# Pairs of blocks in three slots, VectorE steps cut into pieces and a token-major softmax normalisation in a four-layer transformer kernel

## The edit

Four things change together. An exponential takes two blocks, in three slots of two banks, and the ring has 16 blocks, so that a unit never wraps; TensorE runs up to three ticks ahead. The long steps on VectorE (statistics, routing, the second normalisation) and GpSimd's splitting are cut into pieces that stand in the order by themselves, and the order keeps account of how long VectorE and GpSimd are taken. The softmax denominators are no longer spread by a matmul and inverted for 512 columns: a run's result is transposed to tokens on partitions, the reciprocal is taken of the denominators alone, the scaled result is collected for all heads and transposed back in a new step E, and the output projection uses one dense weight. The normalisation ahead of the causal layer moves from VectorE to ScalarE. The diff, cut to its core:

```diff
-EXPB = 3
-RING = 15
+EXPB = (2, 2, 2)
+SLOTS = (3, 3, 3)
+RINGS = (16, 16, 16)
-OSLOTS = 3
+OSLOTS = 2
...
-HOLD = {"D": 18, "F": 12}
+PARTS = {"Q": 4, "R": 5, "Y2": 6, "Y3": 4, "S": 3}
+ROUTE_PARTS = (5, 11)
+def spread_of(step):
+    kind = step[0]
+    dve = {"N": 7, "P1": 4, "P2": 4, "P3": 4, "P4": 4, "F": 5, "D": 6, "E": 4, "W": 4, "Q": 5, "R": 5, "Y2": 5, "Y3": 5,
+           "L": 2, "G": 5, "B": 4, "T": 4, "Y1": 4}
+    pool = {"S": 11 if step[1] < 2 else 22, "VG": 7}
...
 def background():
...
-            if ready(after) and not (on_pe and bank[0] > now):
+            late = any(length and t > now + 5 for length, t in zip(apart, free))
+            if not late and ready(after) and not (on_pe and bank[0] > now):
                 emit(step)
...
+                for k, length in enumerate(apart):
+                    free[k] = max(free[k], now) + length
...
-            now += 5
+            now += 4
...
 # GpSimd: masks
-                            if lo < hi:
-                                area = PR[:, lo:hi, col:col + P]
+                        area = PR[:, first:first + QH, col:col + P]
...
 # ScalarE
+                if kind == "N" and step[1] == 2:
+                    c = step[2]
+                    act.wait_ge(shifted, c + 1)
+                    act.wait_ge(emptied, BANK["P1", *CHAINS[COUNT[step] - 2]])
+                    for q in range(CT):
+                        t = c * CT + q
+                        last = act.activation(XN[:, q, :], X[:, t, :], ACT.Identity,
+                                              bias=SHIFT[:, t:t + 1], scale=RSTD[0][:, t:t + 1])
+                    last.then_inc(xn_set, 1)
...
 # TensorE
-                    if g0 <= t + 2 < g1:
-                        scores(t + 2)
+                    if g0 <= t + ahead < g1:
+                        scores(t + ahead)
...
                 if kind == "D":
...
-                    pe.matmul(PS[:, BG, :], SEL[TB.runs[r][0]][:, :], OSB[r % OSLOTS][:, :],
-                              start=True, stop=True).then_inc(filled, 1)
+                    transposes(lambda k: OSB[r % OSLOTS][:, k * P:(k + 1) * P]).then_inc(filled, 1)
+                if kind == "E":
...
+                    for k in range(CT):
+                        last = pe.transpose(PS[0:M, BG, k * P:(k + 1) * P], AO[:, k, 0:M], w["ident"][:, :])
+                    last.then_inc(filled, 1)
                 if kind == "W":
...
-                            for g, r in enumerate(mine):
...
+                            last = pe.matmul(PS[:, BG, k * P:(k + 1) * P], AT[0:M, k * P:(k + 1) * P], w[f"wo{a}"][0:M, :],
+                                             start=True, stop=True)
...
 # VectorE
+            def go_on(key, work, final):
+                work = running.pop(key, work)
+                rest = next(work, "ended")
...
+                if not final:
+                    running[key] = work
...
                 if kind == "D":
...
-                    v.reciprocal(RCP[:, :], PS[:, BG, :]).then_inc(emptied, 1)
-                    v.wait_ge(emptied, BANK[step])
-                    v.tensor_tensor(o, o, RCP[:, :], ALU.mult).then_inc(normal, 1)
+                    step_done(v.reciprocal(RC[:, :, 0:n], res[:, :, :, L.hd]))
...
+                    v.tensor_tensor(dst, res[:, :, :, 0:L.hd],
+                                    RC[:, :, 0:n].unsqueeze(3).broadcast_to([P, CT, n, L.hd]), ALU.mult)\
+                     .then_inc(normal, 1)
...
+                if kind == "E":
...
+                    v.tensor_copy(AT[0:M, :], PS[0:M, BG, :]).then_inc(emptied, 1)
...
                 if kind == "R":
-                    statistics(1, c, lambda q: Y[:, q, :])
-                    normalise(1, c, Y, lambda q: Y[:, q, :]).then_inc(y_set, 1)
...
+                    if k < 4:
+                        go_on(step[0:3], statistics(1, c, lambda q: Y[:, q, :]), k == 3)
+                    else:
+                        normalise(1, c, Y, lambda q: Y[:, q, :]).then_inc(y_set, 1)
```

More of the change, by code:

```diff
@@ L101, in __init__ @@
                         for pieces in L.run_units(half, range(g * L.pair, (g + 1) * L.pair)):
-                            u = len(self.units)
-                            self.units.append((a, b, half, pieces, len(self.runs), len(self.blocks)))
-                            self.blocks += [(u, h) for h in range(QH)]
+                            blocks += [(len(self.units), h) for h in range(QH)]
+                            self.units.append((a, b, half, pieces, len(self.runs)))
                         self.runs.append((a, b, half, g, start, len(self.units)))
[L106 to L109, removed]
+            for k in range(0, len(blocks), EXPB[a]):
+                for n, (u, h) in enumerate(blocks[k:k + EXPB[a]]):
+                    if h == 0:
+                        self.at.append((at + k + n) % RINGS[a])
+                    if h == QH - 1:
+                        self.exp_of.append(len(self.exps))
+                self.exps.append((a, at + k, blocks[k:k + EXPB[a]]))
+            at += -(-len(blocks) // EXPB[a]) * EXPB[a]
+            self.end_exp.append(len(self.exps))
+        where = {blk: e for e, (a, at, blocks) in enumerate(self.exps) for blk in blocks}
+        for u, (a, b, half, pieces, run) in enumerate(self.units):
             for j, *_ in pieces:
@@ L118, in __init__ @@
         self.value_end = {}
-        for u, (a, b, half, pieces, run, at) in enumerate(self.units):
+        for u, (a, b, half, pieces, run) in enumerate(self.units):
             for j, *_ in pieces:
@@ L123, in __init__ @@
         self.diagonal_of = {u: k for k, u in enumerate(self.diagonals)}
[L125 to L129, removed]
     def products_at(self, p, t):
@@ L135, in products_at, with units_before @@
             return []
-        return [self.blocks[k][0] for k in self.exp_blocks(t - LAGS[p]) if self.blocks[k][1] == QH - 1]
+        return [u for u, h in self.exps[t - LAGS[p]][2] if h == QH - 1]
+    def units_before(self, e):
+        a, at, blocks = self.exps[e]
+        final = at + len(blocks) - 1 - RINGS[a]
+        while e >= 0:
+            if self.exps[e][0] == 2 != a or self.exps[e][0] != 2 == a:
+                return 0
+            if self.exps[e][1] <= final:
+                blocks = self.exps[e][2]
+                return blocks[min(final - self.exps[e][1], len(blocks) - 1)][0] + 1
+            e -= 1
+        return 0
 TB = Tables()
@@ L161, in order, with parts @@
     before = {k: CHAINS[n - 1] for n, k in enumerate(CHAINS) if n}
+    def parts(kind, a, c):
+        for k in range(1, PARTS[kind]):
+            add((kind, a, c, k), ((kind, a, c, k - 1), 0))
     def chain(a, c):
@@ L184, in order @@
         chain(a, c)
-    for n, (key, first, final, at) in enumerate(TB.loads):
+    for n, (key, first, final, u) in enumerate(TB.loads):
         a, b, half, j = key
-        after = [(("S", a, 2 * b), 8), (("S", a, 2 * b + 1), 8)]
+        after = [(("S", a, 2 * b, 2), 8), (("S", a, 2 * b + 1, 2), 8)]
         if n >= KQSLOTS:
@@ L255, in order @@
         g0, g1 = PHASES[p]
-        for t in range(g0 - 2, g1 + LAGS[p]):
+        ahead = SLOTS[2 * p]
+        for t in range(g0 - ahead, g1 + LAGS[p]):
             after = []
-            if g0 <= t + 2 < g1:
-                for k in TB.exp_blocks(t + 2):
-                    a, b, half, pieces, run, _ = TB.units[TB.blocks[k][0]]
+            if g0 <= t + ahead < g1:
+                for u, h in TB.exps[t + ahead][2]:
+                    a, b, half, pieces, run = TB.units[u]
                     after += [(("F", a, b), 10)] + [(("LD", a, b, half, piece[0]), 12) for piece in pieces]
             for u in TB.products_at(p, t):
-                a, b, half, pieces, run, _ = TB.units[u]
+                a, b, half, pieces, run = TB.units[u]
                 after += [(("VG", a, b, piece[0]), 0) for piece in pieces]
                 if run >= OSLOTS:
-                    ra, rc = TB.runs[run - OSLOTS][0], 2 * TB.runs[run - OSLOTS][1] + TB.runs[run - OSLOTS][2]
-                    after.append((("W", ra, rc), 0))
+                    after.append((("D", run - OSLOTS), 0))
             until(after)
             emit(("tick", p, t))
-            if g0 <= t + 2 < g1:
-                at["scores", t + 2] = now
+            if g0 <= t + ahead < g1:
+                at["scores", t + ahead] = now
             for u in TB.products_at(p, t):
@@ L275, in order @@
                     at["EV", TB.units[u][4]] = now
+                    free[0] = max(free[0], now) + 3
+            free[1] = max(free[1], now) + sum(3 for u in TB.products_at(p, t + 1) if u in TB.diagonal_of)
             background()
-            now += 5
+            now += 4
         for i in range(-LOOK, NT[m] * CHUNKS):
@@ L282, in order @@
                 after = [(("W", 1, c) if m == 0 else ("P1", 3, c), 8), (("T", m, c), 6)]
+            if i >= 2 * NT[m] and i % NT[m] == 0:
+                after.append((("Y0", m, i // NT[m] - 2), 0))
```

(44 more changed lines are left out.)

300 lines of the change are left out of this document (169 added, 131 removed).

## The computation

```python
x = L0_attn_x                                           # (4, 1024, 128)
x = x + _layernorm(_L0_attn_ref(_layernorm(x), ...))    # 16 heads of 4 over the left half of the channels
x = x + _layernorm(_L0_ffn_ref(_layernorm(x), ...))     # 16 heads of 4, biased, then 8 experts, 2 chosen, Gelu
x = x + _layernorm(_L1_attn_ref(_layernorm(x), ...))    # 16 heads of 8, causal within 1024 tokens
x = x + _layernorm(_L1_ffn_ref(_layernorm(x), ...))     # 16 experts, 4 chosen in 2 of 4 groups, Silu gate, shared experts
# attention in all three layers
scores = einsum('bhqd,bhkd->bhqk', q, k) * scale
out = einsum('bhqk,bhkd->bhqd', softmax(scores, -1), v) @ Wo
# experts: every expert is computed for every token, and weighted
combine = sum(one_hot(topi, E) * topw[..., None], axis=-2)
```

## Baseline

| what | value |
|---|---|
| time, median of 3 | 2289.6 us (2287.96 to 2291.15) |
| profiled execution: its own time, its span | 2289.11 us, 2287.3 us |
| mean granted TensorE clock | 0.973 of full speed |
| TensorE busy | 1981.2 us (87%) |
| ScalarE busy | 1441.1 us (63%) |
| VectorE busy | 905.6 us (40%) |
| GpSimd busy | 539.9 us (24%) |

### Its profile

The page is one execution under the profiler, slowest core; times in us unless marked ns, Lnnn a source line. Parts: engine busy times, 40 slices in busy tenths (PEclk is TensorE's granted clock), DMA queues, the critical chain, the costliest instruction groups (busy, mean ns, idle before and its releaser), DMA issues.

```text
span 2287.3 us, 30073 instructions
## 1 busy us (share of the span) xinstructions
PE 1981.2 (87%) x11132; PEld 666.4 (29%) x11132; DVE 905.6 (40%) x2748; ACT 1441.1 (63%) x1275; POOL 539.9 (24%) x616
## 2 busy tenths in 40 slices
PE   1789999898988888888989979877878999999998
PEld 0222222122212111123434422222223444444443
DVE  5133333222212020216676654747456432333333
ACT  0799999999999999983333368756762122222221
POOL 0311112111100000000132335332313334443333
PEclk9999999999999999999999989988999999999999
DMA  3312222111111011100122223121400000000000
GB/s 112 91 43 54 64 66 61 45 48 47 48 29 29 25 27 29 29 8 0 37 83 69 74 94 117 62 84 43 168 4 1 5 3 3 5 5 5 5 5 5
DMA packets 84934, 98.91 MB, mean 43 GB/s; under 512 B 8832, under 2 KB 67712, under 8 KB 84096
## 3 DMA queue, kind: packets, MB, share of 16 engines
q1 hardware_dynamic: 84736, 96.26, 14.4%
HBM read 60.58 MB, written 35.65 MB: 42 GB/s over the span
## 4 chain that ended last, share of the span: by engine, by line
PE 51%; ACT 19%; issue 13%; DVE 13%; POOL 1%; DMA 1%; SPq 1%; ACTq 0%; DVEq 0%; POOLq 0%
ACT PR L618 18%; PE PS L770 11%; PE PS L806 10%; PE PS L789 7%; PE PS L790 7%; PE PS L752 6%; PE PS L784 4%; PE PS L850 2%; PE PS L691 1%; DVE ST L943 1%; DVE RCP L1141 1%; PE PS L889 1%; DVE PR L1206 1%; PE PS L876 1%; DVE YN L950 1%
## 5 line engine op out<-in xcount | busy, mean ns | idle before, releaser
L618 ACT ACTIVATE PR<-PS 128x1536 f32<-128x1536 f32 x876 | 1193.5, 1522 | 136.6 <-PE PS L752 131.7
L770 PE MATMUL PS<-PR,VG 128*32 128x512 f32 (+3 forms) x5632 | 712.0, 584 | 26.1 <-POOL PR L578 16.9
L752 PE MATMUL PS<-QG,KG 32*128 32x512 bf16 (+4 forms) x2816 | 392.3, 376 | 127.3 <-ACT PR L618 105.9
L673 ACT ACTIVATE PR<-PS 128x512 f32<-128x512 f32 x200 | 119.3, 597 | 431.7 <-PE PS L790 431.6
L806 PE MATMUL PS<-PR,MW 128*128 128x512 f32 x656 | 342.7, 605 | 26.9 <-DVE PR L1206 26.9
L752 PEld LDWEIGHTS PS<-QG,KG 32*128 32x128 bf16 (+1 forms) x2816 | 99.4, 92 | 701.0 <-ACT PR L618 543.2
L606 POOL TENSOR_TENSOR PR<-PR,WT 128x512 f32<-128x512 f32 x176 | 222.5, 1267 | 329.2 <-DVE PR L1208 329.2
L1208 DVE TENSOR_TENSOR PR<-PR,PS 128x512 f32<-128x512 f32 x200 | 136.4, 687 | 342.0 <-ACT PR L673 341.9
L789 PE MATMUL PS<-MT,MW 128*128 128x512 f32 x400 | 209.6, 606 | 27.3 <-DVE PR L1208 26.2
L790 PE MATMUL PS<-MT,MW 128*128 128x512 f32 x400 | 208.3, 603 | 0.0
L997 DVE COPY OSB<-PS 128x512 f32<-128x512 f32 x32 | 22.1, 692 | 453.0 <-PE PS L770 453.0
(11 more groups left out here) (135 smaller groups left out, 1168.6 us busy)
## 6 DMA issues: line engine op xcount, KB each, us to landing
KG<-k_rows SPq DMA_DIRECT2D x64, 256.0 KB, 3.2
KG<-k_rows SPq DMA_DIRECT2D x32, 512.0 KB, 3.8
QG<-q_rows SPq DMA_DIRECT2D x64, 128.0 KB, 3.4
QG<-q_rows SPq DMA_DIRECT2D x32, 256.0 KB, 4.4
q_rows<-PT SPq DMA_DIRECT2D x16, 192.0 KB, 2.8
k_rows<-PT SPq DMA_DIRECT2D x16, 192.0 KB, 2.8
q_rows<-PT SPq DMA_DIRECT2D x24, 128.0 KB, 2.6
k_rows<-PT SPq DMA_DIRECT2D x24, 128.0 KB, 2.4
```

Of the source, the lines that this page charges most:

```text
L618: act.activation(PR[:, at:at + n, :], PS[:, bank:bank + n, :], ACT.Exp, scale=LAYERS[a].scale).then_inc(exped, 1)
L673: act.activation(h, PS[:, 2 * (i % 2), :], ACT.Silu).then_inc(act_done[1], 1)
L752: last = pe.matmul(PS[:, bank, col:col + CHUNK - off], KG[k][r0:r0 + rows, h // L.hps, kt * P:(kt + 1) * P], QG[k][r0:r0 + rows, h // L.hp ...
L770: last = pe.matmul(PS[32 * h:32 * h + 32, ACC, off:CHUNK], VG[:, v, kt, h, :], PR[:, (at + h) % RING, col:col + CHUNK - off], start=(u == ...
```

## A guess before measuring

ScalarE was to bound the first attention stage, no engine the third layer, TensorE the expert stages; pairs, lead, third layer, its extra instructions and experts summed to 30 - 25 - 45 + 8 - 22 = -54 us: 2236 us, range 2185 to 2285.

## On the chip

The kernel now needs 3.8% less time.

The changed kernel takes 2201.2 us (median of 4 executions, 2199.51 to 2205.18) against 2288.9 us before: a ratio of 0.9618, 95% interval 0.9601 to 0.9635, or 87.7 us less. Stages are cut here at ScalarE's first instruction of each kind: the first exponential, the first Gelu, the first exponential of the causal layer, the first Silu.

The account below looks back on a forecast made before the run.

Parts of the forecast that it names:

- The cost of pairs: Exponentials: 438 more instructions at some 86 ns cost 38 us, about 30 of it in the first attention stage.
- The lead of three slots: Outside the third layer: two exponentials of lead for TensorE return 25 of 35.5 us that ScalarE waits for scores.
- The causal layer: Third layer, no engine full: about half of ScalarE's 96.2 us wait, 45, comes back, less 8 for extra instructions.
- the path through the masks: Third layer: TensorE is held by masks, which stand behind GpSimd work that waits for long VectorE steps.
- two of its three reasons: Third layer: short steps, masks without a wrap and a cheaper reciprocal together should return 45 us.
- The expert stages: Activations or products on VectorE no longer stand behind whole normalisations or routings: 22 of TensorE's 54 us come back.
- The other side: Whole kernel: extra instructions cost all 38 us, waits only change names: about 2320 us; chance 0.17 for slower by over 0.2%.

## Afterwards

### Why the direction and the range held, and three terms did not

**The main cause is that VectorE's long steps are cut, so that the short operations which TensorE, GpSimd and ScalarE wait for get in between.** Before, TensorE waited 26.2 us in the second experts for VectorE's products and 30.7 us in the causal layer for its reciprocals; the four longest of these waits, 8.0 and 10.1 to 10.5 us, each stood behind a whole routing. After, 0.6 us and nothing are left. With the long steps in one go again the changed kernel took 2304.4 us instead of 2201.2 us, and with more room left behind them still 2264.0 us; with the cuts kept, their pieces set at fixed distances and the account of engine times switched off it took 2190.4 us. Of the other parts that a run undid, pairs in three slots cost time, the short reciprocal and the masks without a wrap brought none that shows, and an earlier start was worth 23.2 us. The token-major layout with its dense projection, and the normalisation moved to ScalarE, no run undid, so what they are worth is open.

**The cost of pairs: right in size.** The forecast put 38 us on 438 more exponentials, some 30 us of it in the first attention stage and 8 us in the causal layer. Going back to threes in the first stage alone shortened it from 988.3 to 958.4 us, 29.9 us; in the causal layer alone, from 338.7 to 332.7 us, 5.9 us. Both are net of whatever the third slot gives back, and the second lies within the spread of the total (2198.1 against 2201.2 us). ScalarE's busy time in the first stage, 952.4 us with pairs and 924.9 us before, differs by 27.5 us; its longest unbroken rows, 60 pairs in 55.18 us and 38 threes in 51.15 us, give 0.460 against 0.449 us a block, or 23 us over the stage's 2048 blocks. The Trainium skill, in "ScalarE: Activation LUTs", section "What ACT_TABLE_LOAD costs", gives 186 ns plus 0.833 ns an element, less some 93 ns of overlap back to back. By that page 438 more instructions would cost about 41 us, an estimate; the 35.8 us net that the two runs measured is near it.

**The lead of three slots: wrong.** The step was that of the 35.5 us that ScalarE waited for scores outside the causal layer, 25 us would come back. None did. After the change ScalarE waits 48.8 us there, in the first attention stage, 17.3 us of it before its first exponential; before, 35.5 us, 10.6 us of it before the first. Without those it is 31.5 against 24.9 us. With threes in two slots the wait was 44.1 us, 16.0 us at the start, so 28.1 us. ScalarE was busy for 924.94 of 953.65 us before; it was full already, so that little was left for a lead to give back. That is why the stage came out at +34.6 us and not at +5 us. The lead was never taken away by itself: the run with threes changes the size of the exponentials with it.

**The causal layer: the gain was sized too low, the path through the masks was wrong, and two of its three reasons were empty.** The forecast was 45 us back from short steps, masks without a wrap and a cheaper reciprocal, less 8 us; the layer lost 55.8 us. It had TensorE held by masks, and these waits stayed: 16.9 us before, 16.1 us after. What went were three waits of 10.1 to 10.5 us, 30.7 us in all, in which TensorE stood for the softmax reciprocal and VectorE had a whole routing ahead of it; the reciprocal itself was 3.35 us of each. Behind one of them the granted clock was 0.50 for 4.3 us. So short steps are the part that the runs show: with VectorE's steps in one go the layer took 40.5 us more, and with more room left behind them 20.1 us more. The difference is mostly TensorE's waits for masks, 43.8, 15.4 and 16.1 us in these two runs and in the changed kernel: with whole steps and no room, GpSimd stands at a residual addition waiting for VectorE. Masks that wrap cost nothing that shows (332.7 us with them, in threes and two slots, and 5.5 us of waits for masks). The short reciprocal brought nothing that room in the order did not give as well: with all 512 columns inverted again, and the transposition back moved from 8 to 22 units of the order behind it (4 units are the turn of one exponential), the layer took 334.1 us and the kernel 2192.0 us. Without that room the same reciprocal cost 114.7 us, since TensorE then stood in its order at a background transposition, with the next scores behind it. How the rest of the 55.8 us divides was not tried.

**The expert stages: the right reason, and the wrong half of it.** The forecast was that of 54 us of TensorE's waits for VectorE 22 would come back. In the second experts all did, 26.2 us to 0.6 us, and TensorE's busy time fell by 13.3 us on top, as behind the longer stalls its matmuls ran at the 1.2 GHz level for a while: after a wait of 7.97 us the next pairs took 2.07 and 1.91 us instead of 1.02 us. The stage fell by 38.8 us, and with VectorE's steps in one go it stood at 566.9 us again, before 570.1 us. In the first experts the sum of the waits stayed, 25.0 us after 26.9 us, and the stage moved by 2.6 us, but they are not the same waits. Before, there were eleven, most of them behind whole statistics with their normalisation, or a whole routing, on VectorE. After, there are six, and each comes behind one piece of the second normalisation, four small scalings (L1012), that the new order sets beside GpSimd's splitting of queries and keys (L608 to L617):

```profile
1116.16 1.90 POOL L608 TENSOR_TENSOR SQ<-QKF 128x1024 bf16<-128x1024 f32 x1 [218.96 <-ACT QKF L671]
...
1118.53 6.56 DVE L1012 TENSOR_SCALAR YN<-YN,MEAN,RSTD 128x128 f32<-128x128 f32 x4
...
1122.89 2.12 POOL L617 TENSOR_TENSOR PT<-QKF,PT 128x1024 bf16<-128x1024 f32 x1
...
1125.13 0.69 DVE L1305 TENSOR_TENSOR PR<-PR,WT 128x512 f32<-128x512 f32 x1
1125.87 2.07 PE L860 MATMUL PS<-PR,MW 128*128 128x512 f32 x2 [3.58 <-DVE PR L1305]
```

Four such scalings took 1.11 us before; beside the splitting they took 6.56 to 7.46 us, and the 28 of the stage 42.3 us instead of 7.8 us. In the run with the account of engine times off they took 7.8 us again, the wait was 4.7 us, the granted clock 0.99 instead of 0.94, and the stage 267.8 instead of 295.8 us. So a clash in the new order took there what the cuts had won; whether the account set the two side by side, or the distances that differ in that run, was not tried.

**The start: missing from the sum.** 25.1 us of the gain come before the first exponential. The order before let the statistics of all eight chunks go first on VectorE, and the first normalisation began at 43.1 us; now each chunk's normalisation precedes the next chunk's statistics, and it begins at 7.9 us. With the old order put back alone the first exponential came at 69.9 us instead of 45.6 us and the kernel took 23.2 us longer. The trace of before had it in sight: TensorE's longest single wait, 44.4 us, is for the first normalisation.

**The other side.** The strongest case against was that the extra instructions cost all they can and the waits only change names, through the new transposition and the account that delays steps. It did not come about, but it had something: without the account, with fixed distances in its place, the kernel was 10.8 us faster, and the transposition is harmless only as long as it stands far enough behind the reciprocal.

The forecast of 2236 us was 34.8 us high, and the range of 2185 to 2285 us held the time. By stages the errors were -25.1 (start), +29.6 (first attention), -18.8 (causal) and -19.4 us (experts), 92.9 us in all if signs are left out: that the total was no further off is partly luck, as the first attention stage erred against the other three. A run that undoes one part measures it against the rest of the changed order, so the runs' differences do not add up to 87.7 us.

### What to carry to other kernels

An engine that serves others in a fixed order should not have a chain of small instructions as one step: cut the chain so that what the others wait for can go between, and count a wait of TensorE twice, once for itself and once for the slow stretch behind it (here 25.6 us of waits less came with 13.3 us of busy time less). Then look at what each piece lands beside: here the new order set VectorE's scalings next to GpSimd's splitting, and they took six times as long. A wider lead in buffers did not pay for smaller instructions where the engine that follows was already full. Before crediting a shorter instruction, ask whether a step further back in the order would do as well: here, with room in the order, the kernel with the reciprocal of 3.36 us was no slower than with one of about half a microsecond.

### What the runs showed of the hardware that was not expected

VectorE's cut steps cost it more busy time than the same steps in one go: 248.06 against 217.26 us in the second experts, with one instruction more. Summed by instruction, routing grew from 11.7 to 17.5 us, and most of the rest lies in the small steps of the statistics and in the second normalisation. Part of that at least is their meeting GpSimd. Where a small VectorE operation with two inputs in SBUF starts just behind a GpSimd multiplication (L655), it ends just after that one (here 0.15 us after). One stretch of the timeline after:

```profile
1738.54 0.17 DVE L1118 TENSOR_SCALAR G<-G 128x32 f32<-128x32 f32 x1
1738.70 1.27 POOL L655 TENSOR_TENSOR PR<-PR,WT 128x512 f32<-128x512 f32 x1 [1.67 <-DVE PR L1307]
1738.75 1.37 DVE L1119 TENSOR_TENSOR LG<-LG,G 128x128 f32<-128x128 f32 x1
```

The same operation took 0.29 us before the change, when GpSimd stood still from 1763.1 to 1774.4 us for want of work:

```profile
1768.25 0.29 DVE L1049 TENSOR_TENSOR LG<-LG,G 128x128 f32<-128x128 f32 x1
```

The Trainium skill, in "SBUF — State Buffer", section "SBUF: two separate sides", says that VectorE's operations with two SBUF inputs and GpSimd's that read SBUF take turns at a shared pair of ports, whole instruction by whole instruction; the 1.37 us that end just after the neighbour's 1.27 us agree. Operations with one input tensor were stretched too: the scalings of the first experts, 0.34 us each before the change, took 1.57 us on average and up to 3.17 us, most of them beside GpSimd's splitting. In the stretch of routing above the price was hidden, as TensorE had no gap there; in the first experts it was not, as TensorE's 25.0 us of waits stand behind it.
